# Chunk 0 normalised ahead of chunk 1's sums, with throwaway TensorE products and later input requests

### What does this kernel compute?

```python
h = maximum(layernorm(x), 0)
x = x + graph_conv(h, adj, adj, L0_weight, L0_bias)   # x0, A x0, 2 A(A x0) - x0, for both supports
h = maximum(layernorm(x), 0)
x = x + attention(h, adj, Wh, bh, W_out, b_out)       # 8 heads of 128, then one output head

def gat_layer(x, graph, W, b):
    h = x @ W
    s = einsum('bnd,bmd->bnm', h, h) * graph
    a = softmax(where(s == 0, -1e16, s), axis=2)
    return einsum('bnm,bmd->bnd', a, h) + b
```

### What does the change do?

On VectorE `first_norm(0)` now stands ahead of `centre(1, 1)`. GpSimd waits for the first chunk to be normalised before it squares the second one, and for the second one before it adds the bias to chunks 0 and 1; the bias addition of chunk 0 moves behind the second chunk's power, that of chunk 1 behind the third chunk's squares. TensorE multiplies the identity by a part of adj 14 times in a bank that the convolution overwrites later, in four lots released by the steps of the first normalisation. The input requests of chunks 2 and 3 wait until chunks 0 and 1 have landed.

```diff
--- before.py
+++ after.py
@@ -258,6 +258,8 @@
             xv = x.rearrange("b (p t) k -> p b (t k)", t=T)
             xd = xs[:, :, :, :].rearrange("p b t k -> p b (t k)")
             for c in range(CHUNKS):
+                if c >= 2:
+                    sp.wait_ge(s_ld_x[c - 2], 16)
                 sp.dma_start(xd[:, c * CB:(c + 1) * CB, :], xv[:, c * CB:(c + 1) * CB, :]).then_inc(s_ld_x[c], 16)
                 if c == 0:
                     sp.dma_start(adj_raw[:, :, :], adj.rearrange("(p t) m -> p t m", t=T)).then_inc(s_ld_adj, 16)
@@ -335,11 +337,15 @@
                                    ALU.add).then_inc(s_xb, 1)
 
             pool.wait_ge(s_const, 3)
-            for c in range(2):
-                squares(1, c)
-                power(1, c)
-                residual_bias(c)
+            squares(1, 0)
+            power(1, 0)
+            pool.wait_ge(s_hn, 1)
+            squares(1, 1)
+            power(1, 1)
+            pool.wait_ge(s_hn, 2)
+            residual_bias(0)
             squares(1, 2)
+            residual_bias(1)
             for c in range(CHUNKS):
                 if c + 2 < CHUNKS:
                     power(1, c + 2)
@@ -590,8 +596,8 @@
                 dve.tensor_tensor(conv_w[q, 0, q], l0_raw[q, 0, :], l0_sum[q, :], ALU.subtract)
                 dve.tensor_tensor(conv_w[q, 1, q], l0_raw[q, 1, :], l0_raw[q, 3, :], ALU.add)
                 dve.tensor_scalar(conv_w[q, 2, q], l0_sum[q, :], 2.0, None, ALU.mult).then_inc(s_w_mix, 1)
+            first_norm(0)
             centre(1, 1)
-            first_norm(0)
             variance(1, 1)
             dve.wait_ge(s_ld_adj, 16)
             for t in range(T):
@@ -713,6 +719,18 @@
                     last = pe.transpose(bank[0][:, s * N + t * P:s * N + (t + 1) * P],
                                         adj_raw[:, t, s:N:T], ident[:, :])
             last.then_inc(s_adj_tp, 1)
+
+            def keep_busy(count):
+                for _ in range(count):
+                    pe.matmul(bank[3][:, 0:N], ident[:, :], adj_raw[:, 0, :], start=True, stop=True)
+
+            keep_busy(3)
+            pe.wait_ge(s_ln_sq, 1)
+            keep_busy(3)
+            pe.wait_ge(s_ln_eps, 1)
+            keep_busy(6)
+            pe.wait_ge(s_ln_rs, 1)
+            keep_busy(2)
             pe.wait_ge(s_adj_t, 1)
 
             def transpose_pairs(c):
```

### What did one profiled run look like?

One profiled execution on the slowest core, in us unless ns is written; L12 is line 12 of the kernel. 1 busy time (PEld: TensorE's weight loads), 2 busy tenths in 40 slices (PEclk: granted clock), 3 DMA queues, 4 the chain that ended last, 5 costly groups with the idle time before them and its releaser, 6 DMA issues.

```text
span 793.4 us, 19878 instructions
## 1 busy us (share of the span) xinstructions
PE 727.8 (92%) x6365; PEld 511.0 (64%) x6365; DVE 660.7 (83%) x933; ACT 612.2 (77%) x1800; POOL 438.1 (55%) x796
## 2 busy tenths in 40 slices
PE   1898568999999999999999999999999999999994
PEld 1665445666666667666676666666666666666663
DVE  5475457989999999999999999898999999999972
ACT  1222237888889988898888888988888888889882
POOL 5655315565656555555565656565555655565641
PEclk9999759999999999999999999999999999999997
DMA  7000000000000000000000000000000000000000
GB/s 170 1 0 1 1 20 8 12 11 15 15 13 13 13 13 13 13 13 13 13 13 13 13 13 13 13 13 10 10 13 7 13 13 13 13 13 13 7 8 7
DMA packets 25829, 12.05 MB, mean 15 GB/s; under 512 B 12360, under 2 KB 25680, under 8 KB 25808
## 3 DMA queue, kind: packets, MB, share of 16 engines
q1 hardware_dynamic: 22736, 10.76, 5.5%
q10 hardware_dynamic: 3072, 1.02, 0.6%
HBM read 3.38 MB, written 2.10 MB: 7 GB/s over the span
## 4 chain that ended last, share of the span: by engine, by line
PE 64%; ACT 20%; DVE 6%; issue 6%; POOL 2%; DMA 1%; ACTq 0%; POOLq 0%; SPq 0%; DVEq 0%
PE psum L930 15%; PE psum L905 15%; PE psum L890 11%; ACT pt L505 8%; ACT u L492 7%; PE psum L945 5%; PE psum L852 5%; PE psum L961 4%; PE psum L956 3%; ACT cat L517 2%; PE psum L741 2%; PE psum L734 2%; ACT y L466 2%; POOL sq L321 1%; DVE hn L564 1%
## 5 line engine op out<-in xcount | busy, mean ns | idle before, releaser
L374 POOL TENSOR_SCALAR u<-u,rs 128x256 f32<-128x256 f32 x576 | 344.3, 617 | 8.6 <-DVE rs L667 7.8
L492 ACT ACTIVATE u<-u,shift 128x256 f32<-128x256 f32 x576 | 285.0, 500 | 9.6 <-POOL shift L362 9.6
L633 DVE TENSOR_TENSOR u<-psum,neg_adj 128x1024 f32<-128x1024 f32 (+1 forms) x160 | 175.9, 1099 | 55.1 <-PE psum L890 54.0
L362 POOL TENSOR_SCALAR shift<-least_u 128x4 f32<-128x4 f32 (+1 forms) x160 | 31.7, 198 | 298.6 <-DVE rs L667 191.0
L643 DVE SCALAR_TENSOR_TENSOR u<-u 128x1024 f32<-128x1024 f32 (+1 forms) x160 | 187.0, 1169 | 3.4
L654 DVE TENSOR_REDUCE least_u<-u 128x4 f32<-128x1024 f32 (+1 forms) x160 | 175.8, 1099 | 0.2
L905 PE MATMUL psum<-ident,u 128*128 128x128 f32 x1152 | 162.8, 283 | 5.2 <-POOL u L374 5.2
L905 PEld LDWEIGHTS psum<-ident,u 128*128 128x128 f32 x1152 | 124.6, 142 | 57.1 <-issue 55.1
L505 ACT ACTIVATE pt<-psum 128x1024 f32<-128x1024 f32 (+1 forms) x160 | 148.9, 931 | 5.7 <-PE psum L905 5.7
L930 PE MATMUL psum<-pt,z_now 128*64 128x256 f32 x1024 | 135.6, 385 | 15.9 <-ACT pt L505 12.9
L890 PE MATMUL psum<-zt_now,y 64*128 64x256 f32 x1024 | 139.2, 391 | 1.0 <-DVE u L633 0.5
(11 more groups left out here) (74 smaller groups left out, 573.3 us busy)
## 6 DMA issues: line engine op xcount, KB each, us to landing
zt_now<-zt SPq DMA_DIRECT2D x64, 64.0 KB, 2.0
xs<-in_x_dram SPq DMA_DIRECT2D x4, 512.0 KB, 11.2
z_now<-z SPq DMA_DIRECT2D x32, 64.0 KB, 2.0
out_dram<-xs SPq DMA_DIRECT2D x32, 64.0 KB, 1.6
head_w<-in_L_gnn_Wh_dram ACTq DMA_DIRECT2D x2, 256.0 KB
adj_raw<-in_adj_dram SPq DMA_DIRECT2D x1, 256.0 KB, 4.7
out_w<-in_L_gnn_W_out_dram ACTq DMA_DIRECT2D x1, 256.0 KB
l_raw<-in_L_gnn_weight_dram ACTq DMA_DIRECT2D x2, 80.0 KB, 4.7
```

The costliest lines, as they stand in the source:

```text
L374: last = pool.tensor_scalar(here, here, rs[:, s.buf, h * T + t:h * T + t + 1], 1.0, ALU.mult, ALU.mult)
L492: last = act.activation(here, here, ACT.Exp, bias=shift[:, s.buf, row], scale=-MASKED, accum_out=total[:, s.buf, row])
L633: dve.tensor_tensor(u[:, s.buf, 0:m, :, :].rearrange("p h t n -> p h (t n)"), psum[:, SC:SC + m, :], adj2, ALU.mult).then_inc(a_u, 1)
```

### How fast was the old version?

| | before |
|---|---|
| median of 3 runs | 795.28 us (791.9 to 795.68) |
| profiled execution: its own time | 795.17 us |
| profiled execution: span | 793.4 us |
| TensorE matmul busy | 727.8 us (92%) |
| VectorE busy | 660.7 us (83%) |
| ScalarE busy | 612.2 us (77%) |
| GpSimd busy | 438.1 us (55%) |
| mean granted TensorE clock | 0.974 |

### What did the forecast say?

TensorE's wait for the first normalised chunk was taken to set the start of everything after. Gain 2.9 us with slow products, about 5.3 us with fast ones; 4.4 us was taken, giving 790.9 us, range 787.0 to 794.3.

### What happened to the run time?

| | before | after |
|---|---|---|
| median of 12 runs | 794.98 us (791.79 to 797.97) | 790.55 us (789.23 to 792.55) |
| profiled execution: its own time | 795.17 us | 789.23 us |
| profiled execution: span | 793.4 us | 787.4 us |
| TensorE matmul busy | 727.8 us | 731.1 us |
| VectorE busy | 660.7 us | 660.4 us |

Executions of one kernel differ by some 3 to 6 us, and the profiled one of the changed kernel is the fastest of its twelve while that of the kernel before lies near its median, so differences between single traces can be larger than those of the medians.

The account below looks back on a forecast made before the run.

Parts of the forecast that it names:

- two terms: Front: earlier first normalisation, 2.9 us off the path; throwaway products bringing TensorE's full rate, about 5.3 us in all if fast.
- the main mechanism: Front, VectorE: the first chunk's normalising instruction starts at about 14.05 and ends near 15.3 instead of 18.1 us, 2.9 us gained.
- The engines take turns: VectorE and GpSimd seem to alternate on large elementwise operations; normalising takes 3.36 us beside GpSimd's bias addition, 1.22 when started ahead.
- The throwaway products bring the full rate: Front, TensorE: if they bring the full rate early, first weight products take 2.05 us instead of 3.79.
- an estimate that TensorE itself gains some 4 us: Front, TensorE at full rate: weight products, transposes and half of the second product gain some 4 us more, not all arriving.
- The cap on the gain: GpSimd's third-chunk bias addition ends at about 38.4 us; chunk 0's second normalisation, before at 43.80, can hardly centre before that.
- One step: Front: the second chunk's power starts at about 21.4 us as before, its normalising loses the wait, so TensorE does not wait for it.
- The slower way: Main loop: clock stays at its lower level some 10 us longer, costing about 6 us, time 797 us; chance of slower 0.07.

### Why was the prediction right?

The forecast was 790.9 us and faster, by way of two terms; 790.55 us was measured, against 794.98 before. The direction and the main mechanism hold, the sizes of the parts less well. That the number itself came so close is in part luck: 4.4 us was a middle value between 2.9 us for slow products and 5.3 us for fast ones, the products came out fast, and the loop then started 4.57 us earlier, not 5.3.

**The main cause is the new order of the first normalisation.** The prediction said that the normalising instruction would lose its wait for GpSimd and for the second chunk's sums, worth 2.9 us (its own end times, 18.1 and about 15.3 us, give 2.8). It took 1.23 us instead of 3.36, and TensorE's first product on normalised data started at 15.62 us instead of 18.26, 2.64 us earlier; the rest went to an input that landed 0.23 us later in that execution. With the order alone, without throwaway products and with the old requests, the attention loop started 2.37 us earlier and the kernel took 792.21 us, a ratio of 0.9959 (0.9938 to 0.998) to the kernel before. The whole change started the loop 4.57 us earlier, at a ratio of 0.9954 (0.9936 to 0.9971). So the order brought about half of the gain by the loop starts of single traces, and 3.2 of 4.4 us by the medians. The moves on VectorE and those on GpSimd were not timed apart.

**The engines take turns.** The prediction read from three durations that VectorE and GpSimd exclude each other on large elementwise operations. That holds in both directions (GpSimd's squares took 2.81 us instead of 1.89 beside VectorE's normalisation), and for small ones too: a mean step of 16 elements a partition grew from 0.17 to 2.20 us beside GpSimd's bias addition, while a sum over 1,024 elements a partition, beside another of these additions, kept its 1.21 us. The Trainium skill, "SBUF — State Buffer", section "Who interferes with whom", says that whichever of the two engines starts first holds a shared pair of memory ports for its whole instruction, and that reductions on VectorE do not need it; these rows agree, and those of GpSimd's power, told at the end, do not.

**The throwaway products bring the full rate, as forecast, but what they are worth is less certain than the forecast had it.** In the changed kernel the first weight products took 2.05 us instead of 3.79. The loop started 2.20 us earlier than with the order alone, close to the 2.4 us that the prediction added for this. Behind it stood an estimate that TensorE itself gains some 4 us by the full rate: the last residual sum of chunk 0 started at 35.00 us instead of 41.61, 6.61 us earlier, of which 2.64 us were there at TensorE's first product; that leaves 3.97 us, so this estimate held. But with all of the change except the later requests, the loop started only 0.6 us earlier than with the order alone, since in that trace TensorE's clock fell to its lower level at about 62 us on the path and cost 1.6 us. The times (790.55 us for all, 791.29 us with the early requests, 792.21 us with the order alone) do not settle how much the products bring. Put into the old order, the same products left 2.78 us of idle time ahead of the first normalised chunk, and that chunk's products were slow again; the time was 794.96 us, not distinguishable from before. In that kernel and in two with more throwaway products in the old order, chunk 0's second normalisation began 0.84 to 2.78 us earlier, but the clock then fell between 61 and 70 us and took 2.8 us back.

**The cap on the gain was named rightly and placed 0.75 us off.** The prediction took GpSimd's bias addition for the third chunk to end at 38.4 us and to hold the second normalisation of chunk 0 until then, for a gain of 5.3 us at the full rate. It ended at 39.15 us, because the postponed additions pushed GpSimd's queue further than the prediction allowed: the second chunk's bias addition, which stands ahead of the third chunk's power, ran until 33.81 us, and the power started at 33.92 us, no earlier than before (33.82). VectorE's small step that adds a constant ahead of the power was held by the same addition, 1.06 us instead of 0.17, but GpSimd could not have started the power sooner than 33.81 us anyway. The gain there was 4.58 us. With that addition put behind the next squares, the second centring started at 37.10 us instead of 39.22, and the loop 1.24 us earlier: in the traces this cap is shown. The kernel took 789.46 us, which is hardly told from 790.55.

**One step was wrong in a small way.** The second chunk's normalisation was said not to be what TensorE waits for. With TensorE at its full rate it is: TensorE stood idle for 0.21 us ahead of it, and the chain of waits runs through it.

**The slower way did not come.** The prediction feared that the stretch at the lower clock at the loop's head would last some 10 us longer. It did not grow: the granted clock was at 0.50 until 111 us and back at 1.00 from 112 us, where the kernel before had 0.50 until 117 us. The loop itself was untouched: from its first product to the end of the span it took 690.0 us, and 690.0 to 690.6 us in the six experiments. The kernel before took 691.4 us; its trace shows one more stretch at 0.50, from 128 to 131 us, which may be why the profiled spans differ by more (6.0 us) than the loop starts. That was not tested.

### What carries over to other kernels?

Where VectorE and GpSimd share the work, look in the timeline for an instruction that is several times as long as its twin elsewhere, and at what the other engine started just before it: here reordering the two alone was worth 3.2 of the 4.4 us by the medians. Follow the gain on to the next place where the engines take turns, since work that is only postponed can stand in somebody's way there. Throwaway products that are to bring TensorE to its full rate have to reach to the real work; check in the trace how long they run, at the rate that they bring about, and whether the clock falls later on the path and takes the gain back, as it did here wherever they stood in the old order.

### What did the runs show that was not expected?

- The clock falls within the front part, at places that change with small shifts. A wait of 2.15 us for the fourth chunk was followed by full-rate products in the kernel before and with the order alone, and by weight products at half the rate (3.78 us instead of 2.05, granted clock 0.50) in all three kernels with throwaway products in the old order. A wait of 2.23 us there was followed by 3.28 us with the whole change but early requests, and by 2.05 us with the later bias addition. What tells these apart stays open.
- The granted clock of the kernel before reads 1.00 from 20 to 25 us, while the weight products there take 3.79 us, as long as they take elsewhere at a granted 0.50, the lower of its two levels (1.2 and 2.4 GHz). Early in an execution the durations have to be read beside that column.
- GpSimd's power did not hold VectorE up: in the kernel before, the second chunk's centring started at 13.61 us, while the power ran until 13.99, and took its usual 1.22 us. Not every GpSimd instruction takes turns with VectorE; here the measurement goes against the rule quoted above.
